# The experts' first layer computed by channel, with W1 read from DRAM for each tile

## The chip, the cores and the metric

The kernel runs on one core of a Trainium2 chip. The metric is the device time of one execution in microseconds; the kernel before was timed in three runs, and one further execution was profiled.

## The reference, cut

A small language-model tower: a token embedding, one attention block of a recurrent kind (the first 360 us of the kernel; the change does not touch it), and a mixture of experts in which each token goes to one expert. Only the last matters here. B x T = 2048 tokens, C = 256 channels, E = 8 experts, H = 512 hidden units:

```
x = layernorm(h).reshape(-1, 256)                 # 2048 x 256
gates = softmax((x @ w_red) @ wg_n.T)             # 2048 x 8
scores, idx = gates.max(1), gates.argmax(1)
h1 = gelu(x @ W1[idx] + b1[idx])                  # the expert's 256 -> 512
o  = (h1 @ W2[idx] + b2[idx]) * scores            # the expert's 512 -> 256
return h + o
```

All of it is float32.

## The kernel before, in words

Each engine has its own instruction stream (`sp`, `pool`, `act`, `dve`, `pe` in the code), and semaphores are the only thing that orders one against another. The experts' stage works as follows.

VectorE sorts the tokens by expert: `place` is each token's row in a sorted array, `owner` the expert of each of the 23 tiles of 128 rows (`SORTED` = 16 + 8 - 1; some tiles are partly empty). GpSimd scatters the rows to `sorted_x` in DRAM (L324, 16 indirect DMAs). After that a loop runs over the 23 tiles, on all engines at once, two buffers each (`b` is q % 2). For tile q:

- SP loads the 128 x 256 rows `x_s` (L245, L249).
- `up_x` (L1191): TensorE turns them into `x_sT`, channels on partitions; ScalarE copies that out of PSUM (`copy_x`, L471).
- `up_h` (L1202): two matmuls with `x_sT` as the weights and 512 columns of W1 moving give 128 tokens x 512 hidden.
- `pre` (L770): VectorE adds the bias, which lies in SBUF as a full row on each partition; `gelu_h` (L475): ScalarE's gelu.
- `turn_h` (L1210): TensorE turns the four 128 x 128 blocks; `copy_h` (L479): ScalarE copies them out as `hT`.
- `down_h` (L1219): four matmuls with `hT` as the weights and 256 columns of W2 moving; `result` (L776): VectorE copies the rows out; SP stores them to `sorted_o` (L253).

After the loop GpSimd gathers the rows back (L330, 16 indirect DMAs), VectorE adds them to the result (L796), and SP writes the output.

W1, W2 and the bias of all eight experts lie in SBUF; SP loads them ahead of the stage (L239 to L241, 16 loads of 512 KB and one of 2 MB). Which expert's weights a matmul reads is a register, loaded from `owner` on TensorE and on VectorE. TensorE's order within a tile is `turn_h(q)`, `up_h(q+1)`, `up_x(q+2)`, `down_h(q)`. The loops are hardware loops of two tiles a turn (`Fori` over `PAIRS`), with the first and last tiles written out.

Of the kernel before, what the change touches and what calls it, by code (L numbers as in the profile page):

```python
# [26 lines left out]
FN = FT * 128  # L27

ROUTE = """wgsq wgsum wgmax wginv lg2 topi topf count scan_t more start tiles end base passed start2 place place2 place3 owner owner2 esum score""".split()
SORTED = TILES + E - 1  # L30
PAIRS = (SORTED - 2) // 2
# [33 lines left out]
def build(nc, table, tokens, tok_bias, consts, W, w1, w2, a1, a2, v1, v2, g1, g2, w_red, wg, W1, b1, W2, b2, sorted_x, sorted_o, out):  # L65
    ctx = ExitStack()
    with ctx:
# [88 lines left out]
        W1_sb = carve(E * 2 * HID)  # L156
        W2_sb = carve(E * HC * C)
        b1_sb = carve(E * HID)
# [10 lines left out]
        h_pre = [carve(HID) for _ in range(2)]  # L169
        h_act = [carve(HID) for _ in range(2)]  # L170
# [13 lines left out]
        zero_ok cleared ffn_set wexp_in tot_ps place_u owner_u scattered xs_in0 xs_in1 xsT_ps xsT_ok h_ps pre_ok act_ok hT_ps  # L184
        hT_ok o2_ps o2_ok o_out0 o_out1 back_in0 back_in1 back_in2 back_in3 final_ok out_done""".split()
# [31 lines left out]
        @block.sync  # L217
        def _(sp):
            sp.dma_start(bias_rows, tok_bias[:, :]).then_inc(s["bias_in"], 16)
            sp.dma_start(all_consts, consts[:, :]).then_inc(s["consts_in"], 16)  # L220
            sp.dma_start(w_sb["k"], W[1]).then_inc(s["wk_in"], 16)
            sp.dma_start(w_sb["r"], W[0]).then_inc(s["wr_in"], 16)
            sp.dma_start(w_sb["v"], W[2]).then_inc(s["weights_in"], 16)
            for dst, src in ((v1_sb, v1), (w1_sb, w1), (a1_sb, a1), (g1_sb, g1)):
                sp.dma_start(dst, src[:, :, :]).then_inc(s["weights_in"], 16)
            for dst, src, rows in ((w2_sb, w2, 65), (a2_sb, a2, 128), (v2_sb, v2, 33), (g2_sb, g2, 128)):
                sp.dma_start(dst[0:rows, :], src[:, :]).then_inc(s["weights_in"], 16)
            sp.dma_start(w_sb["o"], W[3]).then_inc(s["weights_in"], 16)

            sp.wait_ge(s["zero_ok"], 1)  # L230
            sp.dma_start(sorted_x.rearrange("(q p) c -> p q c", p=128),
                         zero_row.unsqueeze(1).broadcast_to([128, SORTED, C])).then_inc(s["cleared"], 16)

            sp.wait_ge(s["slab_ok"], SLABS)
            sp.dma_start(wred_sb, w_red[:, :, :]).then_inc(s["ffn_in"], 16)
            sp.dma_start(wg_sb[0:E, :], wg[:, :]).then_inc(s["ffn_in"], 16)
            sp.dma_start(b2_sb[0:E, :], b2[:, :]).then_inc(s["ffn_in"], 16)
            for e in range(E):
                sp.dma_start(W1_sb[:, e * 2 * HID:(e + 1) * 2 * HID], W1[e]).then_inc(s["wexp_in"], 16)  # L239
                sp.dma_start(W2_sb[:, e * HC * C:(e + 1) * HC * C], W2[e]).then_inc(s["wexp_in"], 16)  # L240
            sp.dma_start(b1_sb, b1[:, :]).then_inc(s["wexp_in"], 16)  # L241

            sp.wait_ge(s["scattered"], 16 * TILES)
            for q in range(2):
                sp.dma_start(x_s[q], sorted_x[q * 128:(q + 1) * 128, :]).then_inc(s[f"xs_in{q}"], 16)  # L245

            def load(q, b):
                sp.wait_ge(s["xsT_ps"], q - 1)
                sp.dma_start(x_s[b], sorted_x[bass.ds(q * 128, 128), :]).then_inc(s[f"xs_in{b}"], 16)  # L249

            def store(q, b):
                sp.wait_ge(s["o2_ok"], q + 1)
                sp.dma_start(sorted_o[bass.ds(q * 128, 128), :], o_s[b]).then_inc(s[f"o_out{b}"], 16)  # L253

            load(2, 0)
            load(3, 1)
            with sp.Fori(1, PAIRS) as j:
                for b in range(2):
                    load(2 * j + b + 2, b)
                    store(2 * j + b - 2, b)  # L260
            for q in range(2 * PAIRS, SORTED + 2):
                if q + 2 < SORTED:
                    load(q + 2, q % 2)
                store(q - 2, q % 2)
# [70 lines left out]
        def _(act):  # L335
# [131 lines left out]
            def copy_x(q, b):  # L467
                act.wait_ge(s["xsT_ps"], q + 1)
                if not isinstance(q, int) or q >= 2:
# [3 lines left out]
            def gelu_h(q, b):  # L473
                act.wait_ge(s["pre_ok"], q + 1)
                nc.scalar.activation(h_act[b], h_pre[b], ACT.Gelu).then_inc(s["act_ok"], 1)  # L475

            def copy_h(q, b):
                act.wait_ge(s["hT_ps"], q + 1)
                nc.scalar.copy(hT[b], ps[:, 4 + b, :].rearrange("p (a t) -> p a t", a=HC)).then_inc(s["hT_ok"], 1)  # L479

            def act_tile(q, b, more=2):
                copy_h(q, b)
                if more == 2:
                    copy_x(q + 2, b)
                if more:
                    gelu_h(q + 1, 1 - b)

            copy_x(0, 0)
            copy_x(1, 1)
            gelu_h(0, 0)  # L490
            act_tile(0, 0)
            act_tile(1, 1)
            with act.Fori(1, PAIRS) as j:
                for b in range(2):
                    act_tile(2 * j + b, b)
            for q in range(2 * PAIRS, SORTED):
                act_tile(q, q % 2, min(2, SORTED - 1 - q))

        @block.vector
        def _(dve):  # L500
# [266 lines left out]
            def pre(q, b):  # L767
                e = dve.value_load(owner[0:1, bass.ds(q, 1)], min_val=0, max_val=E - 1)
                dve.wait_ge(s["h_ps"], q + 1)
                V.tensor_tensor(h_pre[b], ps[:, 2 + b, :], b1_sb[:, bass.ds(e * HID, HID)], ALU.add).then_inc(s["pre_ok"], 1)  # L770

            def result(q, b):
                dve.wait_ge(s["o2_ps"], q + 1)
                if not isinstance(q, int) or q >= 2:
                    dve.wait_ge(s[f"o_out{b}"], 16 * (q // 2) if isinstance(q, int) else (q - b) * 8)
                V.tensor_copy(o_s[b], ps[:, 6 + b, 0:C]).then_inc(s["o2_ok"], 1)  # L776

            dve.wait_ge(s["wexp_in"], 16 * (2 * E + 1))
            dve.wait_ge(s["owner_u"], 1)
            pre(0, 0)  # L780
            pre(1, 1)
            result(0, 0)
            pre(2, 0)
            result(1, 1)
            with dve.Fori(1, PAIRS) as j:
                for b in range(2):
                    q = 2 * j + b
                    pre(q + 1, 1 - b)
                    result(q, b)
            for q in range(2 * PAIRS, SORTED):  # L790
                if q + 1 < SORTED:
                    pre(q + 1, 1 - q % 2)
                result(q, q % 2)
# [6 lines left out]
        def _(pe):  # L800
# [383 lines left out]
            pe.wait_ge(s["wexp_in"], 16 * (2 * E + 1))  # L1184

            def up_x(q, b):
                pe.wait_ge(s[f"xs_in{b}"], 16 * (q // 2 + 1) if isinstance(q, int) else (q - b) * 8 + 16)
                if not isinstance(q, int) or q >= 2:
# [5 lines left out]
            def owner_of(q):  # L1194
                return pe.value_load(owner[0:1, bass.ds(q, 1)], min_val=0, max_val=E - 1)

            def up_h(q, b, e):
                pe.wait_ge(s["xsT_ok"], q + 1)
                if not isinstance(q, int) or q >= 2:
                    pe.wait_ge(s["pre_ok"], q - 1)  # L1200
                for p in range(2):
                    last = mm(ps[:, 2 + b, :], x_sT[b][:, p, :], W1_sb[:, bass.ds(e * (2 * HID) + p * HID, HID)], start=p == 0, stop=p == 1)  # L1202
                last.then_inc(s["h_ps"], 1)

            def turn_h(q, b):
                pe.wait_ge(s["act_ok"], q + 1)
                if not isinstance(q, int) or q >= 2:
                    pe.wait_ge(s["hT_ok"], q - 1)
                for m in range(HC):
                    last = nc.tensor.transpose(ps[:, 4 + b, m * 128:(m + 1) * 128], h_act[b][:, m * 128:(m + 1) * 128], ident)  # L1210
                last.then_inc(s["hT_ps"], 1)

            def down_h(q, b):
                e = owner_of(q)
                pe.wait_ge(s["hT_ok"], q + 1)
                if not isinstance(q, int) or q >= 2:
# [6 lines left out]

            def pe_tile(q, b, more=2):

                if more:
                    e = owner_of(q + 1)
                turn_h(q, b)
                if more:
                    up_h(q + 1, 1 - b, e)  # L1230
                if more == 2:
                    up_x(q + 2, b)
                down_h(q, b)

            up_x(0, 0)
            up_x(1, 1)
            up_h(0, 0, owner_of(0))
            pe_tile(0, 0)
            pe_tile(1, 1)
            with pe.Fori(1, PAIRS) as j:  # L1240
                for b in range(2):
                    pe_tile(2 * j + b, b)
            for q in range(2 * PAIRS, SORTED):
                pe_tile(q, q % 2, min(2, SORTED - 1 - q))
# [63 lines left out]
```

## Time and profile before

| | us |
|---|---|
| median of 3 runs | 553.35 (552.35 to 556.78) |
| the profiled execution, its own time | 551.42 |
| its span, first to last instruction | 549.6 |
| TensorE matmul busy | 448.7 (82%) |
| TensorE weight loads busy | 331.5 (60%) |
| VectorE busy | 287.8 (52%) |
| ScalarE busy | 213.8 (39%) |
| GpSimd busy | 158.5 (29%) |

Busy shares are averages over the whole span, in which the attention takes about two thirds; the experts' tiles run from 417.6 us (first tile of rows asked for) to 521.9 us (last one stored). PE is TensorE's matmuls, PEld its weight loads, which overlap them. A float32 matmul stands in the trace as two passes, a turn as one, and each pass has its weight load. A matmul's end in the trace is modelled; the distance from one start to the next is the better measure of what a pass costs.

### The profile page before, as it was taken

The page shows a single profiled execution, that of the slowest core. Times are in us where ns is not written, and L with a number is a line of the kernel's source. Part 1 is how long each engine was busy: PE and PEld are TensorE (multiplying, and loading weights), DVE is VectorE, ACT ScalarE, POOL GpSimd, SP SyncE. Part 2 cuts the span into 40 slices and gives each one's busy share as a digit, 9 for nine tenths or more (in the row PEclk, how much of TensorE's full clock was granted, in tenths as well). Part 3 has the DMA queues.
Part 4 walks back from the last instruction along what each step waited for, and adds up shares of the span by engine and source line. Part 5 has one row for each costly group of instructions (what it writes and reads, how often), then busy time and mean ns, then how long its engine had stood idle before and what let it go on. Part 6 is the DMA issues. An engine that isn't in the chain of part 4 may idle for free.

```text
span 549.6 us, 23374 instructions
## 1 busy us (share of the span) xinstructions
PE 448.7 (82%) x10547; PEld 331.5 (60%) x10548; DVE 287.8 (52%) x657; ACT 213.8 (39%) x420; POOL 158.5 (29%) x141
## 2 busy tenths in 40 slices
PE   0487998999999999999998968559287999999700
PEld 0356686787787886877877767445143667667500
DVE  2567784865875967858767541251642222222222
ACT  0294743745736537447355110125001334334200
POOL 4736142431523443324224130100172000000073
PEclk9998998999999999999999875769555999999955
DMA  8700000000000000000000000049532121121145
GB/s 287 267 8 3 4 5 4 4 5 6 4 5 4 5 5 4 5 5 4 5 4 5 4 5 4 2 143 413 220 105 76 49 67 61 63 67 57 39 134 172
DMA packets 18789, 31.96 MB, mean 58 GB/s; under 512 B 2576, under 2 KB 14346, under 8 KB 18570
## 3 DMA queue, kind: packets, MB, share of 16 engines
q1 hardware_dynamic: 16362, 24.25, 12.5%
q0 software_dynamic: 2336, 6.30, 3.7%
q8 instruction: 81, 1.33, 1.0%
q14 instruction: 10, 0.08, 0.1%
HBM read 20.32 MB, written 10.22 MB: 56 GB/s over the span
## 4 chain that ended last, share of the span: by engine, by line
PE 69%; DVE 12%; POOL 7%; DMA 4%; issue 4%; ACT 3%; POOLq 0%; DVEq 0%; ACTq 0%
PE ps L1202 8%; PE ps L1219 7%; PE ps L819 6%; PE ps L812 5%; PE ps L922 3%; POOL sorted_x L324 3%; POOL arena L330 3%; PE ps L824 2%; DVE arena L525 2%; PE ps L1210 2%; PE ps L831 2%; PE ps L1060 2%; PE ps L898 1%; PE ps L1156 1%; PE ps L863 1%
## 5 line engine op out<-in xcount | busy, mean ns | idle before, releaser
L525 DVE SCALAR_TENSOR_TENSOR arena<-arena 128x256 f32<-128x256 f32 x96 | 48.8, 558 | 7.0 <-PE ps L863 6.0
L330 POOL DMA_INDIRECT arena<-sorted_o,arena x16 | 15.7, 983 | 110.6 <-DMA sorted_o<-arena 106.0
L1202 PE MATMUL ps<-arena 128*128 x92 | 44.8, 611 | 0.3 <-ACT arena L471 0.3
L1219 PE MATMUL ps<-arena 128*128 x184 | 43.6, 380 | 0.8 <-ACT arena L479 0.8
L770 DVE TENSOR_TENSOR arena<-ps,arena 128x512 f32<-128x512 f32 x23 | 15.9, 692 | 47.8 <-PE ps L1202 47.8
L819 PE MATMUL ps<-arena 128*128 128x256 f32 x128 | 36.6, 435 | 1.0 <-ACT arena L449 0.8
L812 PE MATMUL ps<-arena 128*128 128x256 f32 x128 | 35.3, 424 | 2.6 <-DVE arena L525 2.6
L1219 PEld LDWEIGHTS ps<-arena 128*128 128x128 f32 x184 | 33.2, 190 | 5.0 <-issue 1.5
L471 ACT COPY arena<-ps 128x256 f32<-128x256 f32 x23 | 8.6, 373 | 58.8 <-PE ps L1191 58.7
L812 PEld LDWEIGHTS ps<-arena 128*128 128x128 f32 x128 | 25.8, 211 | 7.8 <-issue 2.9
L819 PEld LDWEIGHTS ps<-arena 128*128 128x128 f32 x128 | 26.1, 214 | 6.7 <-issue 1.8
L324 POOL DMA_INDIRECT sorted_x<-arena x16 | 15.6, 975 | 43.5 <-DVE arena L744 39.0
L291 POOL TENSOR_TENSOR arena<-arena 128x512 f32<-128x512 f32 x8 | 8.4, 1044 | 65.2 <-ACT arena L374 65.2
L776 DVE COPY arena<-ps 128x256 f32<-128x256 f32 x23 | 9.8, 424 | 28.4 <-PE ps L1219 28.4
L1202 PEld LDWEIGHTS ps<-arena 128*128 128x128 f32 x92 | 16.2, 196 | 12.2 <-issue 12.2
L310 POOL TENSOR_TENSOR arena<-arena 128x512 f32<-128x512 f32 x8 | 10.2, 1278 | 44.0 <-ACT arena L401 43.9
L659 DVE TENSOR_TENSOR arena<-ps,arena 128x512 f32<-128x512 f32 x8 | 5.5, 692 | 33.1 <-PE ps L819 33.1
L842 PE MATMUL ps<-arena 128*128 128x128 f32 x32 | 5.7, 303 | 20.5 <-ACT arena L351 18.9
L479 ACT COPY arena<-ps 128x512 f32<-128x512 f32 x23 | 13.5, 587 | 20.6 <-PE ps L1210 20.6
L313 POOL TENSOR_TENSOR arena<-arena 128x512 f32<-128x512 f32 x8 | 10.2, 1270 | 37.5 <-DVE arena L653 37.5
L824 PE MATMUL ps<-arena 65*128 65x256 f32 (+1 forms) x64 | 18.9, 420 | 0.0
L475 ACT ACTIVATE arena<-arena 128x512 f32<-128x512 f32 x23 | 14.5, 630 | 10.2 <-DVE arena L770 10.2
(265 smaller groups left out, 1086.5 us busy)
## 6 DMA issues: line engine op xcount, KB each, us to landing
arena<-W SPq DMA_DIRECT2D x16, 512.0 KB, 9.5
sorted_x<-arena SPq DMA_DIRECT2D x1, 2944.0 KB, 14.3
arena<-sorted_x SPq DMA_DIRECT2D x23, 128.0 KB, 2.0
sorted_o<-arena SPq DMA_DIRECT2D x23, 128.0 KB, 1.7
arena<-b SPq DMA_DIRECT2D x1, 2048.0 KB, 20.3
out<-arena SPq DMA_DIRECT2D x16, 128.0 KB, 2.6
arena<-W SPq DMA_DIRECT2D x4, 256.0 KB, 6.0
arena<-consts SPq DMA_DIRECT2D x1, 738.5 KB, 5.6
```

The lines of the kernel that those rows point to most:

```text
L324: pool.indirect_dma_start(out=sorted_x[:, :], out_offset=bass.IndirectOffsetOnAxis(ap=place[:, t:t + 1], axis=0), in_=xn2[:, t, :], in_off ...
L330: pool.indirect_dma_start(out=back[:, t, :], out_offset=None, in_=sorted_o[:, :], in_offset=bass.IndirectOffsetOnAxis(ap=place[:, t:t + 1] ...
L475: nc.scalar.activation(h_act[b], h_pre[b], ACT.Gelu).then_inc(s["act_ok"], 1)
L479: nc.scalar.copy(hT[b], ps[:, 4 + b, :].rearrange("p (a t) -> p a t", a=HC)).then_inc(s["hT_ok"], 1)
L525: last = V.scalar_tensor_tensor(out=mix[j % 3][:, p, :], in0=xx[:, p].rearrange("p b t -> p (b t)"), scalar=mixed_by[MIXES[j]][:, p:p + 1] ...
L770: V.tensor_tensor(h_pre[b], ps[:, 2 + b, :], b1_sb[:, bass.ds(e * HID, HID)], ALU.add).then_inc(s["pre_ok"], 1)
L812: last = mul(pair(ps[:, bank, :], h2), w[:, kt, h2 * 128:(h2 + 1) * 128], src[:, kt, :], start=kt == 0, stop=kt == 1)
L819: last = mul(ps[:, bank, c * C:(c + 1) * C], src[:, kt, c * 128:(c + 1) * 128], w[:, kt, :], start=kt == 0, stop=kt == 1)
L824: last = mul(ps[:, bank, c * C:(c + 1) * C], src[0:rows, c * 128:(c + 1) * 128], w[0:rows, :], start=True, stop=True)
L922: last = mul(ps[quarter(b), bank, u * 2 * L:(u + 1) * 2 * L], chunk(src, h // 2, c)[half(hp), quarter(b)], ar[par][half(hp), h // 2, c, b, ...
L1202: last = mm(ps[:, 2 + b, :], x_sT[b][:, p, :], W1_sb[:, bass.ds(e * (2 * HID) + p * HID, HID)], start=p == 0, stop=p == 1)
L1219: last = mm(ps[:, 6 + b, 0:C], hT[b][:, m, :], W2_sb[:, bass.ds(e * (HC * C) + m * C, C)], start=m == 0, stop=m == HC - 1)
```

## The change

`up_h` swaps its operands: blocks of 128 hidden units of W1 become the weights and the turned rows `x_sT` move, 128 columns at a time, in eight matmuls. The result has hidden units on partitions and tokens along the row, which is what `down_h` takes, so `turn_h` and `copy_h` are gone and the gelu writes `hT` itself. The bias is then one value per partition and block; it is stored behind W1's rows and broadcast along the row by `pre`. W1 with its bias, 4112 bytes a partition, is no longer kept for all experts: SP reads the tile's owner into a register and loads that expert's W1 into one of three buffers (`WB`), as soon as `pre` of three tiles back is done. All loops are written out.

```diff
+WB = 3
...
-        W1_sb = carve(E * 2 * HID)
+        W1_s = [carve(2 * HID + HC) for _ in range(WB)]
...
-                sp.dma_start(W1_sb[:, e * 2 * HID:(e + 1) * 2 * HID], W1[e]).then_inc(s["wexp_in"], 16)
                 sp.dma_start(W2_sb[:, e * HC * C:(e + 1) * HC * C], W2[e]).then_inc(s["wexp_in"], 16)
-            sp.dma_start(b1_sb, b1[:, :]).then_inc(s["wexp_in"], 16)
+            def load_w(q):
+                if q >= WB:
+                    sp.wait_ge(s["pre_ok"], q - WB + 1)
+                e = sp.value_load(owner[0:1, q:q + 1], min_val=0, max_val=E - 1)
+                sp.dma_start(W1_s[q % WB], W1[bass.ds(e, 1)].rearrange("e p x -> (e p) x")).then_inc(s[f"w1_in{q % WB}"], 16)
...
+            sp.wait_ge(s["owner_u"], 1)
+            for q in range(WB):
+                load_w(q)
             sp.wait_ge(s["scattered"], 16 * TILES)
+            load_x(0)
+            load_x(1)
+            load_x(2)
+            load_x(3)
+            for q in range(SORTED):
+                if q + 1 + WB < SORTED and q:
+                    load_w(q + 1 + WB)
+                elif not q:
+                    load_w(WB)
+                    load_w(WB + 1)
+                if q + 4 < SORTED:
+                    load_x(q + 4)
                 sp.wait_ge(s["o2_ok"], q + 1)
+                sp.dma_start(sorted_o[q * 128:(q + 1) * 128, :], o_s[q % 2]).then_inc(s[f"o_out{q % 2}"], 16)
...
+                nc.scalar.activation(hT[q % 2], h_pre[q % 2], ACT.Gelu).then_inc(s["act_ok"], 1)
+            copy_x(0)
+            copy_x(1)
+            gelu_h(0)
+            for q in range(SORTED):
+                if q + 2 < SORTED:
+                    copy_x(q + 2)
+                if q + 1 < SORTED:
+                    gelu_h(q + 1)
...
-                V.tensor_tensor(h_pre[b], ps[:, 2 + b, :], b1_sb[:, bass.ds(e * HID, HID)], ALU.add).then_inc(s["pre_ok"], 1)
+                V.tensor_tensor(h_pre[b], ps[:, 2 + b, :].rearrange("p (m t) -> p m t", m=HC),
+                                W1_s[q % WB][:, 2 * HID:2 * HID + HC].unsqueeze(2).broadcast_to([128, HC, 128]), ALU.add).then_inc(s["pre_ok"], 1)
...
+                pe.wait_ge(s[f"w1_in{q % WB}"], 16 * (q // WB + 1))
                 pe.wait_ge(s["xsT_ok"], q + 1)
-                for p in range(2):
-                    last = mm(ps[:, 2 + b, :], x_sT[b][:, p, :], W1_sb[:, bass.ds(e * (2 * HID) + p * HID, HID)], start=p == 0, stop=p == 1)
+                for m in range(HC):
+                    for p in range(2):
+                        last = mm(ps[:, 2 + b, m * 128:(m + 1) * 128], W1_s[q % WB][:, p * HID + m * 128:p * HID + (m + 1) * 128], x_sT[b][:, p, :],
+                                  start=p == 0, stop=p == 1)
...
+            up_x(0)
+            up_x(1)
+            up_h(0)
+            for q in range(SORTED):
+                if q + 1 < SORTED:
+                    up_h(q + 1)
+                if q + 2 < SORTED:
+                    up_x(q + 2)
+                down_h(q)
```

TensorE's order in one middle tile before, from the turns (L1210) by `up_h` (L1202), `up_x` (L1191) and the owner's load (L1195) to the first step of `down_h` (L1219); the brackets name the semaphores that a step waits for:

```order
L1210 MATMUL ps<-arena 128x128 [waits hT_ok,act_ok]
L1210 MATMUL ps<-arena 128x128 x3
L1198 REGISTER_ALU
L1202 ISA [waits pre_ok,xsT_ok]
L1202 MATMUL ps<-arena 128x512
L1202 ISA
L1202 MATMUL ps<-arena 128x512
L1191 MATMUL ps<-arena 128x128 [waits xsT_ok,xs_in1]
L1191 MATMUL ps<-arena 128x128
L1195 TENSOR_LOAD arena
L1195 ISA x2
L1219 ISA [waits o2_ok,hT_ok]
```

And the same place now, with `up_h` at L1185, `up_x` at L1174 and `down_h` at L1196:

```order
L1185 MATMUL ps<-arena 128x128 [waits pre_ok,xsT_ok,w1_in0]
L1185 MATMUL ps<-arena 128x128 x7
L1174 MATMUL ps<-arena 128x128 [waits xsT_ok,xs_in0]
L1174 MATMUL ps<-arena 128x128
L1191 TENSOR_LOAD arena
L1191 ISA x2
L1196 ISA [waits o2_ok,act_ok]
L1196 MATMUL ps<-arena 128x256
```

The turns have left; the wait for the gelu (`act_ok`), which stood at the head of the tile, stands at `down_h` behind `up_h` of the next tile; a wait for the weights (`w1_in`) is new at `up_h`.

SP's queue in a middle tile before, a load of rows (L249) and a store (L253):

```order
L249 ISA [waits xsT_ps]
L249 DMA arena<-sorted_x 128x256
L252 REGISTER_ALU
L253 ISA [waits o2_ok]
L253 DMA sorted_o<-arena 128x256
```

And now, with the owner's load (L242) and the load of W1 (L243) ahead of them:

```order
L242 TENSOR_LOAD arena [waits pre_ok]
L242 ISA x2
L243 ISA
L243 DMA arena<-W 128x1028
L248 DMA arena<-sorted_x 128x256 [waits xsT_ps]
L267 DMA sorted_o<-arena 128x256 [waits o2_ok]
```

The load of rows and the store now stand behind SP's wait for `pre` and behind the load of W1.

## Rows read from the trace of the kernel before

**Rows 1.** The chain of waits, experts' stage: start us, us, what.
```profile
415.18 2.41 DMA sorted_x<-arena
...
421.15 3.46 PE ps L1202 x4
...
424.75 0.70 DVE arena L770
...
425.48 0.64 ACT arena L475
...
426.17 0.66 PE ps L1210 x4
...
434.59 0.44 PE ps L1210 x4
435.03 1.72 PE ps L1202 x4
436.75 0.22 PE ps L1191 x2
436.97 1.73 PE ps L1219 x8
438.70 0.44 PE ps L1210 x4
...
516.44 0.51 PE ps L1210 x4
...
516.97 0.59 ACT arena L479
...
517.71 2.00 PE ps L1219 x8
...
522.18 0.97 POOL arena L330
```
**Rows 2.** By stretch: busy us of PE, PEld, DVE, ACT, POOL; PEclk, DMA share, GB/s.
```profile
396.00:417.60 21.60, 18.45 (x48) 9.52 (x48) 9.63 (x22) 0.00 (x0) 15.58 (x16) 0.50 0.28 97
434.59:512.56 77.97, 77.97 (x345) 53.98 (x343) 21.20 (x38) 30.23 (x57) 0.00 (x0) 1.00 0.19 61
```
**Rows 3.** The page's costliest groups: busy us, mean ns of one, idle before.
```profile
L770 DVE TENSOR_TENSOR arena<-ps,arena 128x512 f32<-128x512 f32 x23 | 15.9, 692 | 47.8 <-PE ps L1202 47.8
...
L479 ACT COPY arena<-ps 128x512 f32<-128x512 f32 x23 | 13.5, 587 | 20.6 <-PE ps L1210 20.6
```
**Rows 4.** Timeline of TensorE in the attention, matmuls (PE) and weight loads (PEld).
```profile
111.53 0.38 PE L893 MATMUL ps<-arena 128*128 128x128 f32 x2
111.75 0.60 PE L892 MATMUL ps<-arena 128*128 128x256 f32 x2
...
113.19 0.97 PEld L903 LDWEIGHTS ps<-arena 128*128 128x128 f32 x8
```
**Rows 5.** Groups of weight loads over the whole kernel, columns as in rows 3.
```profile
L903 PEld LDWEIGHTS ps<-arena 128*128 128x128 f32 x64 | 7.7, 191 | 0.7 <-DVE arena L574 0.4
```
**Rows 6.** DMA from 363.4 to 394 us in 40 slices; then issues, median us to landing.
```profile
GB/s 0 21 49 203 343 380 418 386 402 412 412 412 407 418 407 418 412 423 418 428 396 412 418 402 418 402 412 412 412 402 578 380 386 428 514 386 193 21 32 0
...
arena<-W SPq DMA_DIRECT2D x16, 512.0 KB, 9.5
arena<-sorted_x SPq DMA_DIRECT2D x23, 128.0 KB, 2.0
```
**Rows 7.** Timeline: issues on SP's queue, and VectorE writing the owner table.
```profile
372.48 1.05 SPq L240 DMA_DIRECT2D arena<-W  x1
...
395.63 0.18 DVE L751 CAST arena<-arena 128x23 uint32<-128x23 f32 x1
...
437.16 0.35 SPq L249 DMA_DIRECT2D arena<-sorted_x  x1
```
**Rows 8.** TensorE's gaps without a releaser: us in total, times, longest.
```profile
PE ps L1060 <- issue: 1.6, 1, 1.6
...
PE ps L967 <- issue: 0.8, 2, 0.4
```

More of the change, by code:

```diff
@@ L27 @@
 FN = FT * 128
+WB = 3
 ROUTE = """wgsq wgsum wgmax wginv lg2 topi topf count scan_t more start tiles end base passed start2 place place2 place3 owner owner2 esum score""".split()
 SORTED = TILES + E - 1
-PAIRS = (SORTED - 2) // 2
 DECAY = -0.6065306597126334
@@ L62, in turns, with build @@
                 yield step, turn + ahead
-def build(nc, table, tokens, tok_bias, consts, W, w1, w2, a1, a2, v1, v2, g1, g2, w_red, wg, W1, b1, W2, b2, sorted_x, sorted_o, out):
+def build(nc, table, tokens, tok_bias, consts, W, w1, w2, a1, a2, v1, v2, g1, g2, w_red, wg, W1, W2, b2, sorted_x, sorted_o, out):
     ctx = ExitStack()
@@ L155, in build @@
         b2_sb = carve(C)
-        W1_sb = carve(E * 2 * HID)
+        W1_s = [carve(2 * HID + HC) for _ in range(WB)]
         W2_sb = carve(E * HC * C)
-        b1_sb = carve(E * HID)
         ones_sb = carve(128)
@@ L168, in build @@
         x_sT = [carve(2, 128) for _ in range(2)]
-        h_pre = [carve(HID) for _ in range(2)]
-        h_act = [carve(HID) for _ in range(2)]
+        h_pre = [carve(HC, 128) for _ in range(2)]
         hT = [carve(HC, 128) for _ in range(2)]
@@ L183, in build @@
         red_ps red_ok wgsd_ok wgn_ok wgT_ps wgT_ok lg2_ps topv_ok onehot_ok dif_ok exp_ok picked_ok pT_ps pT_ok b2_ps b2_ok
-        zero_ok cleared ffn_set wexp_in tot_ps place_u owner_u scattered xs_in0 xs_in1 xsT_ps xsT_ok h_ps pre_ok act_ok hT_ps
-        hT_ok o2_ps o2_ok o_out0 o_out1 back_in0 back_in1 back_in2 back_in3 final_ok out_done""".split()
+        zero_ok cleared ffn_set wexp_in tot_ps place_u owner_u scattered xs_in0 xs_in1 xsT_ps xsT_ok h_ps pre_ok act_ok w1_in0 w1_in1 w1_in2
+        o2_ps o2_ok o_out0 o_out1 back_in0 back_in1 back_in2 back_in3 final_ok out_done""".split()
         s = {n: sem(n) for n in names}
@@ L238, in _ @@
             for e in range(E):
-                sp.dma_start(W1_sb[:, e * 2 * HID:(e + 1) * 2 * HID], W1[e]).then_inc(s["wexp_in"], 16)
                 sp.dma_start(W2_sb[:, e * HC * C:(e + 1) * HC * C], W2[e]).then_inc(s["wexp_in"], 16)
-            sp.dma_start(b1_sb, b1[:, :]).then_inc(s["wexp_in"], 16)
-            sp.wait_ge(s["scattered"], 16 * TILES)
[L244 to L249, printed above, removed]
@@ L251, in store @@
-            def store(q, b):
-                sp.wait_ge(s["o2_ok"], q + 1)
[L253 to L264, printed above, removed]
+            def load_w(q):
[3 more added lines that the diff above has]
+                sp.dma_start(W1_s[q % WB], W1[bass.ds(e, 1)].rearrange("e p x -> (e p) x")).then_inc(s[f"w1_in{q % WB}"], 16)
@@ new lines, in load_x @@
+            def load_x(q):
+                if q >= 2:
+                    sp.wait_ge(s["xsT_ps"], q - 1)
+                sp.dma_start(x_s[q % 2], sorted_x[q * 128:(q + 1) * 128, :]).then_inc(s[f"xs_in{q % 2}"], 16)
+            sp.wait_ge(s["owner_u"], 1)
+            for q in range(WB):
+                load_w(q)
+            sp.wait_ge(s["scattered"], 16 * TILES)
+            load_x(0)
[10 more added lines that the diff above has]
+                    load_x(q + 4)
+                sp.wait_ge(s["o2_ok"], q + 1)
+                sp.dma_start(sorted_o[q * 128:(q + 1) * 128, :], o_s[q % 2]).then_inc(s[f"o_out{q % 2}"], 16)
@@ L465, in _, with copy_x, gelu_h @@
             nc.scalar.activation(ex, ex, ACT.Exp).then_inc(s["exp_ok"], 1)
-            def copy_x(q, b):
+            def copy_x(q):
+                b = q % 2
                 act.wait_ge(s["xsT_ps"], q + 1)
-                if not isinstance(q, int) or q >= 2:
+                if q >= 2:
                     act.wait_ge(s["h_ps"], q - 1)
                 nc.scalar.copy(x_sT[b], ps[:, b, 0:256].rearrange("p (a t) -> p a t", a=2)).then_inc(s["xsT_ok"], 1)
-            def gelu_h(q, b):
+            def gelu_h(q):
                 act.wait_ge(s["pre_ok"], q + 1)
[L475 to L497, printed above, removed]
+                nc.scalar.activation(hT[q % 2], h_pre[q % 2], ACT.Gelu).then_inc(s["act_ok"], 1)
[7 more added lines that the diff above has]
+                    gelu_h(q + 1)
         @block.vector
@@ L765, in _, with pre, result @@
                 V.tensor_tensor(res[:, t, :], ps[:, 4 + t % 2, 0:C], res[:, t, :], ALU.add).then_inc(s["b2_ok"], 1)
-            def pre(q, b):
-                e = dve.value_load(owner[0:1, bass.ds(q, 1)], min_val=0, max_val=E - 1)
+            def pre(q):
+                b = q % 2
                 dve.wait_ge(s["h_ps"], q + 1)
-                V.tensor_tensor(h_pre[b], ps[:, 2 + b, :], b1_sb[:, bass.ds(e * HID, HID)], ALU.add).then_inc(s["pre_ok"], 1)
-            def result(q, b):
+                V.tensor_tensor(h_pre[b], ps[:, 2 + b, :].rearrange("p (m t) -> p m t", m=HC),
+                                W1_s[q % WB][:, 2 * HID:2 * HID + HC].unsqueeze(2).broadcast_to([128, HC, 128]), ALU.add).then_inc(s["pre_ok"], 1)
+            def result(q):
+                b = q % 2
                 dve.wait_ge(s["o2_ps"], q + 1)
-                if not isinstance(q, int) or q >= 2:
-                    dve.wait_ge(s[f"o_out{b}"], 16 * (q // 2) if isinstance(q, int) else (q - b) * 8)
+                if q >= 2:
+                    dve.wait_ge(s[f"o_out{b}"], 16 * (q // 2))
                 V.tensor_copy(o_s[b], ps[:, 6 + b, 0:C]).then_inc(s["o2_ok"], 1)
[L778 to L790, printed above, removed]
+            pre(0)
+            for q in range(SORTED):
                 if q + 1 < SORTED:
-                    pre(q + 1, 1 - q % 2)
-                result(q, q % 2)
+                    pre(q + 1)
+                result(q)
             for t in range(TILES):
@@ L1183, in _, with up_x @@
             pe.wait_ge(s["b2_ok"], TILES)
[L1184 to L1188, printed above, removed]
+            pe.wait_ge(s["wexp_in"], 16 * E)
+            def up_x(q):
+                b = q % 2
+                pe.wait_ge(s[f"xs_in{b}"], 16 * (q // 2 + 1))
+                if q >= 2:
                     pe.wait_ge(s["xsT_ok"], q - 1)
@@ L1192, in up_x, with up_h, down_h @@
                 last.then_inc(s["xsT_ps"], 1)
-            def owner_of(q):
-                return pe.value_load(owner[0:1, bass.ds(q, 1)], min_val=0, max_val=E - 1)
-            def up_h(q, b, e):
+            def up_h(q):
+                b = q % 2
+                pe.wait_ge(s[f"w1_in{q % WB}"], 16 * (q // WB + 1))
                 pe.wait_ge(s["xsT_ok"], q + 1)
-                if not isinstance(q, int) or q >= 2:
+                if q >= 2:
                     pe.wait_ge(s["pre_ok"], q - 1)
-                for p in range(2):
-                    last = mm(ps[:, 2 + b, :], x_sT[b][:, p, :], W1_sb[:, bass.ds(e * (2 * HID) + p * HID, HID)], start=p == 0, stop=p == 1)
+                for m in range(HC):
+                    for p in range(2):
+                        last = mm(ps[:, 2 + b, m * 128:(m + 1) * 128], W1_s[q % WB][:, p * HID + m * 128:p * HID + (m + 1) * 128], x_sT[b][:, p, :],
+                                  start=p == 0, stop=p == 1)
                 last.then_inc(s["h_ps"], 1)
-            def turn_h(q, b):
+            def down_h(q):
+                b = q % 2
+                e = pe.value_load(owner[0:1, q:q + 1], min_val=0, max_val=E - 1)
                 pe.wait_ge(s["act_ok"], q + 1)
[L1207 to L1216, printed above, removed]
+                if q >= 2:
                     pe.wait_ge(s["o2_ok"], q - 1)
@@ L1222, in _ @@
             pe.wait_ge(s["owner_u"], 1)
[L1224 to L1244, printed above, removed]
+            up_x(0)
+            up_x(1)
+            up_h(0)
+            for q in range(SORTED):
+                if q + 1 < SORTED:
[3 more added lines that the diff above has]
+                down_h(q)
 def kernel(**inputs):
@@ L1293 @@
         "w_red": two(a["L0_ffn_w_red"]), "wg": a["L0_ffn_wg"],
-        "W1": np.ascontiguousarray(a["L0_ffn_W1"].reshape(E, 2, 128, HID).transpose(0, 2, 1, 3)),
-        "b1": np.ascontiguousarray(np.broadcast_to(a["L0_ffn_b1"].reshape(1, E * HID), (128, E * HID))),
+        "W1": np.concatenate([a["L0_ffn_W1"].reshape(E, 2, 128, HID).transpose(0, 2, 1, 3).reshape(E, 128, 2 * HID),
+                              a["L0_ffn_b1"].reshape(E, HC, 128).transpose(0, 2, 1)], axis=2),
         "W2": np.ascontiguousarray(a["L0_ffn_W2"].reshape(E, HC, 128, C).transpose(0, 2, 1, 3)),
```

## The prediction

> **What bounds the kernel now.** I read the chain of waits first, over the experts' stage alone, because the page's shares are averages over stages with different limits. From 424.61 us on (421.15 + 3.46) the chain hardly leaves TensorE, and one tile repeats to the hundredth [rows 1]: the turns of `turn_h` 0.44 us, `up_h` 1.72, `up_x` 0.22, `down_h` 1.73, then the next tile's turns. That is 4.11 us, the distance from 434.59 to 438.70. The reader is to see that the four pieces add up to the whole period, so no other engine has a part in it. The table by stretches says the same: between 434.59 and 512.56 TensorE is busy 77.97 of 77.97 us, VectorE 21.20, ScalarE 30.23, the DMA engines 0.19 of their time, at a granted clock of 1.00 [rows 2]. So in this stage TensorE's time counts one for one, and ScalarE's and VectorE's count only where TensorE stands still for them. It does so twice: at the first tile, where after `up_h` it waits for VectorE's bias (to 425.45) and ScalarE's gelu (to 426.12) and starts the turns at 426.17; and at the last, where the turns end at 516.95, ScalarE copies for 0.59 and `down_h` begins at 517.71 [rows 1].
>
> **The turns go.** `turn_h` leaves TensorE, with its copy `copy_h` on ScalarE. In a middle tile that is 0.44 us of the period, all of it on the path [rows 1]. ScalarE's copies (23 of 587 ns) are hidden in the middle and cost 0.59 at the end [rows 1, 3].
>
> **`up_h` in blocks.** Before, two matmuls of 512 columns stand in the trace as four passes of 0.43 us; now eight matmuls of 128 columns will stand as sixteen passes. The columns streamed are the same, 2048 in all, so by streaming alone it stays at 1.72 us, 0.1075 a pass. What is new is sixteen weight loads of 128 columns instead of four, and only 128 columns of streaming to hide each. The trace has three near cases at full clock. In the attention's line 893 two passes of 128 columns with untransposed fp32 weights start at 111.53 and the next matmul starts at 111.75: 0.110 a pass, loads included [rows 4]. In line 903, where a pass streams 2 columns and nothing can hide, eight loads take 0.97 us; with the last one's 0.19 off, seven steps of 0.111 [rows 4]. And the 64 loads of that line occupy 7.7 us over the kernel, 0.120 each with their ends [rows 5]. I take 0.110, since line 893 has the very shape of the new passes: 16 x 0.110 = 1.76 us, with 1.72 (streaming alone) and 16 x 0.120 = 1.92 as ends. A new middle tile is then 1.76 + 0.22 + 1.73 = 3.71 us, from 3.67 to 3.87.
>
> A rule of the Trainium skill speaks against this. Its page "TensorE: Matmul & The Clock Gate", section "Back-to-back issue gap", says that in a stream of weight loads and matmuls both set the spacing, and gives some 81 ns a matmul at 128 columns where streaming alone has 56. By that ratio, as an estimate, a pass would cost 0.1075 x 81/56 = 0.155 us, `up_h` 2.49, a tile 4.44, and the change would come out near 558 us. Line 893 does not show that surcharge: its pair takes 0.22, not 0.31.
>
> **The order, first and last tile.** `up_h(1)` now follows `up_h(0)` directly, and `down_h(0)` asks for the gelu only after `up_h(1)` and `up_x(2)`, 1.98 us later; the gelu is there 1.56 us after the end of `up_h(0)` (424.61 to 426.17) [rows 1]. So the start's stall is covered. At the end `down_h(22)` comes after `down_h(21)`, 1.73 us after `up_h(22)`: covered too, with 0.17 us to spare. If that cover fails it costs a few tenths, once. In the middle the gelu has 0.22 + 1.73 + 1.76 + 0.22 us, over twice what it needs; VectorE's `pre` is 692 ns, and its whole work 21.20 of 77.97 us [rows 2, 3]. `pre` gets a bias broadcast along the row in place of a stored row; I leave its time, and even twice 692 ns would fit.
>
> **The weights from DRAM.** A tile's 514 KB go out on SP's queue when `pre(q+1)` is done, 0.84 us after `up_h(q+1)` ends (424.61 to 425.45 [rows 1]), and are wanted three starts later: 3 x 3.71 - 1.76 - 0.84 = 8.5 us. SP also reads the owner into a register and issues; an issue takes 0.35 us as a rule and 1.05 behind a full queue [rows 7], so some 7.5 us remain at worst. The trace has no lone load of this size. Bounds: a 128 KB tile of rows lands in 2.0 us, and the other 386 KB (395,000 bytes) at the 412 GB/s of the big loads add 0.96, together 3.0; the 512 KB loads of before, sixteen in a row, took 9.5 [rows 6]. I take 3.0, as the queue holds one or two transfers here: the stage moves 61 GB/s now [rows 2], the new load adds 526,000 bytes in 3.71 us, 142 GB/s, and the 203 together are half of what the queue has shown. Behind the waiting SP stand `load_x(q+4)`, wanted by `up_x` two tiles on, and the store of tile q, which has the longest time of all. With 3.0 us none is late, and I cost this at nothing on the path; at 9.5 it is a rival below. The first three loads start at the owner's table (395.81 us [rows 7]) and run beside the scatter, which ends at 417.59 [rows 1]; DMA is 0.28 busy there [rows 2]. That the loads ahead of the stage shrink by 6 MB gains nothing: their traffic has run out before 394 [rows 6], and nobody waited for it.
>
> **The written-out loop.** TensorE loses one of two owner loads, two register computations and the branch, all of it beside its matmuls. Straight code can starve: in the attention, all straight, the trace has gaps with no releaser, the largest group 1.6 us and the next 0.8 for two, over thousands of matmuls [rows 8]. Over 23 tiles I take nothing, at most 1 us.
>
> **The sum.** Before, from the end of `up_h(0)` at 424.61 to the end of `down_h(22)` at 519.71: 95.1 us. Now 21 middle tiles x 3.71 = 77.9, then `up_h(22)` and `down_h(21)` 1.76 + 1.73 = 3.5, then `down_h(22)` 2.00 as now: 83.4. The gain is 11.7 us. What lies ahead (the first `up_h` included, 3.46 us in place of 1.72 on the same work up to there) and what follows (store, gathers, output) stays. The profiled execution, 551.42 us with a span of 549.6, would take 539.7; it lies 1.93 below the median of the runs, so in median terms 553.35 - 11.7 = 541.6 us.
>
> **Rivals.**
> 1. *The loads do not hide* behind 128 columns: a pass costs load plus streaming, 0.111 + 0.1075 = 0.218, `up_h` 3.49, a tile 5.44. 22 x 1.73 = 38 us more: 580, slower. It decides from 0.143 us a pass, where 22 x 16 x 0.033 eats 11.7 us. For it: in line 903 a load's record lasts 0.19 us, longer than a pass streams. Against it: line 893 pays 0.110, and `turn_h`'s own passes have 128 columns and one load each and run at 0.44 / 4 = 0.11. Hidden by half, a pass costs the mean of 0.110 and 0.218, 0.164, a tile 4.57: 22 x 0.86 = 19 more, 561. Chance 0.05 for the whole, 0.02 for the half. The page's ratio above lies close to the half.
> 2. *The weights come late.* At 9.5 us a landing, three tiles take 9.5 + 1.05 + 1.76 + 0.84 = 13.2, a tile 4.39: 21 x 0.68 = 14.3 more, 556; the gain is used up at 9.1 us. For it stands only the row of the queued loads. Chance 0.06.
> 3. *Fetching of straight code*: one gap of 0.4 us a tile would cost 22 x 0.4 = 8.8: 550.4. Chance 0.04.
> 4. *The gelu's way is on the path after all*, TensorE waiting some 0.3 us in each tile: 22 x 0.3 = 6.6, 548. Nothing in the rows is for it but ScalarE's order, in which `copy_x(q+2)` stands ahead of `gelu_h(q+1)`. Chance 0.03.
>
> **How the numbers follow.** The forecast has 0.80. Its own spread: 0.9 us below (passes at 0.1075), 3.5 above (0.120), and executions from 1.0 below the median to 3.4 above: 538.8 to 547.5, which is also the range for 8 in 10, since the rivals' 0.20 may stay outside. A measurement of this kernel tells about 1% (5.5 us) from no change. Faster by more: the forecast and the mild ends of rivals 2 and 4, 0.84. Within 1%: rival 3 and the rest of rivals 2 and 4, 0.09. Slower: rival 1, both forms, 0.07.
>
> **What would show it.** Right: a tile period near 3.71 us with TensorE never idle between the first `up_h` and the last `down_h`; sixteen passes of `up_h` at 0.110; no row with TensorE waiting for a weight load; landings near 3 us; the gathers starting near 510.5 in place of 522.2 [rows 1]. Wrong: passes at 0.14 or more (rival 1), TensorE's first `up_h` pass idle behind DMA in every tile (rival 2), gaps without releaser (3), or idle before `down_h` behind ScalarE (4).

## The result, and the profile after

The changed kernel took 543.02 us (median of 10 runs, 536.44 to 550.23) against 555.2 us of the kernel before (10 runs, 549.29 to 560.22). The ratio is 0.979, with a 95% interval of 0.974 to 0.985: of 555.2 us that is 11.5 us less, 8.4 to 14.7. The forecast was 11.7 us less and 541.6 us. Executions of one kernel differ by some per cent, so every ratio here is taken over the fast executions alone, and the profiles of e2 and e8 are of slow ones.

The chain of waits of the changed kernel, which lists in order of time the work that ended last, over the experts' stage (start us, us, what; `up_x` is L1174, `up_h` L1185, `down_h` L1196):

```profile
417.45 1.09 PE ps L1174 x4
...
418.67 5.17 PE ps L1185 x32
423.84 0.22 PE ps L1174 x2
424.06 1.73 PE ps L1196 x8
425.79 1.78 PE ps L1185 x16
427.57 0.22 PE ps L1174 x2
427.79 1.73 PE ps L1196 x8
429.52 1.78 PE ps L1185 x16
431.30 0.22 PE ps L1174 x2
431.52 0.32 issue
431.84 1.99 PE ps L1196 x8
...
501.02 1.78 PE ps L1185 x16
502.81 3.55 PE ps L1196 x16
...
```

The turns and ScalarE's copy are no longer in it. A middle tile is 1.78 + 0.22 + 1.73 = 3.73 us (425.79 to 429.52) where it was 4.11 [rows 1]. No wait is left at the start: `up_h(0)` and `up_h(1)` run as one piece of 32 passes, and `down_h(0)` follows without a gap. At the end `down_h(21)` and `down_h(22)` run as one piece of 16. Before, the same places in the chain were the first turn of the rows, the turns ahead of the third `up_h`, and those ahead of the last:

```profile
419.78 1.10 PE ps L1191 x4
...
430.49 0.44 PE ps L1210 x4
...
512.56 0.44 PE ps L1210 x4
```

From the first turn of the rows to the last pass of `down_h` the stage takes 506.36 - 417.45 = 88.9 us; before it took 519.71 - 419.78 = 99.9. That is 11.0 us. The start, up to the third `up_h`, takes 8.34 in place of 10.71 us; the 20 periods from there to the last `up_h` take 75.23 (425.79 to 501.02) in place of 82.07; the rest takes 5.34 in place of 7.15. So the middle gives 6.8 us and the two ends, with their own turns, 2.4 and 1.8. At 4.10 and 3.73 us a period the middle would give 20 x 0.37 = 7.4; the missing 0.6 is the gap at 431.52 with the slower `down_h` behind it.

The spans differ by more, 549.6 against 535.9. Of the 13.7 us, 11.0 lie in the stage, 2.3 ahead of it, where TensorE's work was not changed, and 0.4 behind it: the stage begins at 417.45 here, at 419.78 before, and elsewhere between 417.4 and 424.0 in most profiles below, of either kernel. The attention does not run equally long twice, so I compare stages wherever the question is one of a few us.

The same stretch by engines, with granted clock, DMA share and GB/s:

```profile
417.00:424.00 7.00, 6.42 (x39) 5.98 (x40) 0.81 (x2) 2.66 (x4) 0.00 (x0) 0.68 0.18 52
424.00:505.50 81.50, 81.18 (x558) 76.14 (x557) 24.45 (x44) 21.70 (x43) 0.00 (x0) 1.00 0.66 195
```

TensorE is busy 81.18 of 81.50 us; the missing 0.32 is the one gap of the chain at 431.52. Against [rows 2] its weight loads rose from 53.98 of 77.97 us to 76.14 of 81.50, ScalarE fell from 30.23 to 21.70 us in these two stretches, and the share of the DMA engines went from 0.19 to 0.66. The groups of the page (busy us, mean ns of one) and the landings:

```profile
L1185 PE MATMUL ps<-arena 128*128 128x128 f32 x368 | 46.1, 280 | 0.1
...
L1196 PE MATMUL ps<-arena 128*128 x184 | 43.6, 380 | 0.3 <-issue 0.3
...
L761 DVE TENSOR_TENSOR arena<-ps,arena 128x512 f32<-128x512 f32 x23 | 15.9, 692 | 35.9 <-PE ps L1185 35.9
...
arena<-W SPq DMA_DIRECT2D x23, 514.0 KB, 3.9
...
arena<-sorted_x SPq DMA_DIRECT2D x23, 128.0 KB, 3.9
sorted_o<-arena SPq DMA_DIRECT2D x23, 128.0 KB, 3.6
```

`pre` with its broadcast bias takes 692 ns, to the nanosecond what it took [rows 3]. No idle time of `up_h` has a DMA behind it. But a weight load lands in 3.9 us, not 3.0, and the tiles of rows, which stand behind it in SP's queue, need 3.9 instead of 2.0 [rows 6].

### The profile page after: what moved, and what is told of

It is laid out like the page before. It is cut to its first block, busy times and chain, and to the rows that moved or that the text cites. A ratio compares the mean times of both kernels' runs of the same rounds, so it can differ in the third digit from the quotient of the medians.

```text
span 535.9 us, 23307 instructions
## 1 busy us (share of the span) xinstructions
PE 440.1 (82%) x10731; PEld 348.3 (65%) x10731; DVE 286.4 (53%) x656; ACT 200.4 (37%) x397; POOL 158.8 (30%) x141
## 4 chain that ended last, share of the span: by engine, by line
PE 70%; DVE 11%; POOL 7%; issue 4%; DMA 4%; ACT 4%; POOLq 0%; DVEq 0%; ACTq 0%
PE ps L1185 8%; PE ps L1196 7%; PE ps L801 6%; PE ps L794 6%; PE ps L904 3%; POOL sorted_x L327 3%; POOL arena L333 3%; PE ps L806 2%; PE ps L1042 2%; PE ps L813 2%; DVE arena L516 1%; PE ps L880 1%; PE ps L1138 1%; PE ps L972 1%; PE ps L845 1%
## 5 line engine op out<-in xcount | busy, mean ns | idle before, releaser
L516 DVE SCALAR_TENSOR_TENSOR arena<-arena 128x256 f32<-128x256 f32 x96 | 47.5, 544 | 6.0 <-PE ps L845 5.0
L1185 PEld LDWEIGHTS ps<-arena 128*128 128x128 f32 x368 | 45.8, 197 | 1.6 <-issue 0.5
L1185 PE MATMUL ps<-arena 128*128 128x128 f32 x368 | 46.1, 280 | 0.1
L1196 PE MATMUL ps<-arena 128*128 x184 | 43.6, 380 | 0.3 <-issue 0.3
L1196 PEld LDWEIGHTS ps<-arena 128*128 128x128 f32 x184 | 33.2, 190 | 4.3 <-issue 0.8
L801 PEld LDWEIGHTS ps<-arena 128*128 128x128 f32 x128 | 26.4, 216 | 6.9 <-issue 1.8
L794 PEld LDWEIGHTS ps<-arena 128*128 128x128 f32 x128 | 25.2, 206 | 7.6 <-issue 2.9
L824 PE MATMUL ps<-arena 128*128 128x128 f32 x32 | 5.7, 303 | 20.1 <-ACT arena L354 17.6
L279 POOL DMA_INDIRECT arena<-table,arena x16 | 16.1, 1006 | 8.6 <-issue 4.6
L824 PEld LDWEIGHTS ps<-arena 128*128 128x128 f32 x32 | 3.7, 150 | 22.8 <-issue 22.8
```

Of the source, the lines that this page charges most:

```text
L279: pool.indirect_dma_start(out=res[:, t, :], out_offset=None, in_=table[:, :], in_offset=bass.IndirectOffsetOnAxis(ap=ids[:, t:t + 1], axis ...
L516: last = V.scalar_tensor_tensor(out=mix[j % 3][:, p, :], in0=xx[:, p].rearrange("p b t -> p (b t)"), scalar=mixed_by[MIXES[j]][:, p:p + 1] ...
L794: last = mul(pair(ps[:, bank, :], h2), w[:, kt, h2 * 128:(h2 + 1) * 128], src[:, kt, :], start=kt == 0, stop=kt == 1)
L801: last = mul(ps[:, bank, c * C:(c + 1) * C], src[:, kt, c * 128:(c + 1) * 128], w[:, kt, :], start=kt == 0, stop=kt == 1)
L1185: last = mm(ps[:, 2 + b, m * 128:(m + 1) * 128], W1_s[q % WB][:, p * HID + m * 128:p * HID + (m + 1) * 128], x_sT[b][:, p, :], start=p == ...
L1196: last = mm(ps[:, 6 + b, 0:C], hT[b][:, m, :], W2_sb[:, bass.ds(e * (HC * C) + m * C, C)], start=m == 0, stop=m == HC - 1)
```

## The experiments

My theory: the gain is TensorE's own time, the four turns of a tile (0.44 us, less the 0.06 that `up_h`'s sixteen short passes cost more than its four long ones), with the two stalls at the ends. Rivals: the written-out loops gave it (register work and branches gone); or it has to do with where W1 lies; and for the steps of the sum, that loads of weights or landings are nearer to the path than I took them. Stages, first turn to last `down_h` pass:

| kernel | stage, us | period, us | ratio to before (95%) |
|---|---|---|---|
| before | 99.9 | 4.10 | |
| changed (again) | 88.5 | 3.73 | 0.975 (0.967 to 0.983) |
| e1 loops written out only | 99.9 | 4.10 | 0.998 (0.993 to 1.003) |
| e2 idle turns put back | 98.5 | 4.17 | 0.999 (0.993 to 1.005) |
| e4 W1 in SBUF | 88.3 | 3.73 | 0.978 (0.970 to 0.986) |
| e3 half columns | 135.9 | 5.47 | 1.066 (1.059 to 1.074) |
| e5 two buffers | 91.3 | 3.73 to 5.2 | 0.975 (0.966 to 0.985) |
| e6 one buffer | 192.9 | 7.4 to 9.3 | (one run, 643.43 us) |
| e7 bias apart | 89.4 | 3.73 | 0.977 (0.970 to 0.985) |
| e8 kept busy | 89.8 | 3.73 | 1.006 (1.002 to 1.009) |

**The changed kernel again.** No edit. 

> The changed kernel once more, beside the others on the same chip. By every theory 0.975 to 0.985 of the kernel before, a tile period of 3.73 us.

Measured 0.975 and a period of 3.73. The stage, 422.76 to 511.26 us, has none of the gap of the first profile: 88.5 us, 11.4 below before.

**e1, only the loops written out**, the edit to the kernel before:

```diff
-            with pe.Fori(1, PAIRS) as j:
+            for j in range(1, PAIRS):
```

and the same on `sp`, `act` and `dve`. 

> The kernel before with its loops over the tiles written out and nothing else changed. Turns theory (the gain is TensorE's four turns a tile, and the two stalls at the ends): register work and the branch ran beside the matmuls, so the period stays 4.11 us and the time within 0.5% of before. Loop theory (registers, branch and the loop's set-up cost the time): period under 4.0 us and a good part of the 12 us gained, 0.98 to 0.99.

Its chain of waits, in a middle tile:

```profile
451.11 0.44 PE ps L1210 x4
451.54 1.72 PE ps L1202 x4
453.26 0.22 PE ps L1191 x2
453.48 1.73 PE ps L1219 x8
455.21 0.44 PE ps L1210 x4
```

Piece by piece the tile of [rows 1], and the stage is the same to a tenth. The loop theory falls: registers and branches were done beside the matmuls, for without the loops no piece is shorter.

**e2, idle turns put back**, the edit to the changed kernel:

```diff
+                for m in range(HC):
+                    nc.tensor.transpose(ps[:, 4 + q % 2, m * 128:(m + 1) * 128], cst["before"], ident)
                 if q + 1 < SORTED:
                     up_h(q + 1)
```

> The changed kernel with four idle turns a tile of a constant 128 x 128 block put back on TensorE, at the place of the old ones, with no wait and no reader; results unchanged. Turns theory: 0.44 us a tile comes back, period 4.17 us, 23 x 0.44 = 10 us over the changed kernel, 0.995 to 1.0 of before (the stalls at the ends stay away). If something else than TensorE's own time set the period (the copy on ScalarE, the waits between the engines), the turns hide and the period stays near 3.73.

Its chain of waits (the idle turns are L1205):

```profile
445.30 0.44 PE ps L1205 x4
445.73 1.79 PE ps L1185 x16
447.52 0.22 PE ps L1174 x2
447.74 1.73 PE ps L1196 x8
449.47 0.44 PE ps L1205 x4
```

4.17 us as forecast, the stage 10.0 us over the changed kernel's 88.5, and the kernel's time back at that of before. With nobody waiting for them and with ScalarE's copy still away, the turns cost what they cost in the old kernel. This run and e1 show the cause from both sides. The middle tiles ran at a granted clock of 1.00, as the changed kernel's do. The 1.4 us by which this stage is still below that of before are what the new order saves at the two ends, some 2.8 us, less 20 periods that are 0.07 longer (4.17 against 4.10).

**e4, W1 in SBUF**: eight buffers filled ahead of the stage, `W1_s[q % E]` read in tile q (so the first layer takes expert q mod 8 and not the owner, and the output is not the reference's), no `load_w`:

```diff
-        W1_s = [carve(2 * HID + HC) for _ in range(WB)]
+        W1_s = [carve(2 * HID + HC) for _ in range(E)]
...
+                sp.dma_start(W1_s[e], W1[e]).then_inc(s["wexp_in"], 16)
```

> The changed kernel with W1 and its bias for all eight experts in SBUF, loaded ahead of the stage as before; no load per tile. A tile takes the expert of its number (q mod 8) in place of its owner in the first layer, so the output is not the reference's. Turns theory: the loads from DRAM cost nothing, period 3.73 us, time within 0.5% of the changed kernel. Weights theory (the loads per tile delay something: the rows, the stores, the first tiles): 2 us or more faster than the changed kernel.

The stage is 88.3 us against 88.5, the ratio the changed kernel's. Its landings:

```profile
arena<-sorted_x SPq DMA_DIRECT2D x23, 128.0 KB, 2.0
sorted_o<-arena SPq DMA_DIRECT2D x23, 128.0 KB, 1.7
```

The rows land in 2.0 us again and the stores in 1.7. So the loads from DRAM do delay the rows and stores by 1.9 us each, and that costs nothing that the stage shows. Neither does the first layer gain by where W1 lies.

**e3, half columns**, to see what sets a pass's time:

```diff
-                    for p in range(2):
-                        last = mm(ps[:, 2 + b, m * 128:(m + 1) * 128], W1_s[...], x_sT[b][:, p, :], start=p == 0, stop=p == 1)
+                    for c in range(0, 128, 64):
+                        for p in range(2):
+                            last = mm(ps[:, 2 + b, m * 128 + c:m * 128 + c + 64], W1_s[...], x_sT[b][:, p, c:c + 64], start=p == 0, stop=p == 1)
```

> The changed kernel with each matmul of the first layer split into two of 64 moving columns: the same columns streamed, twice the weight loads, 32 in a tile. Load theory (a pass costs the larger of its load, some 0.11 us, and its streaming, so 128 columns just cover a load): the pass stays at 0.11, the layer takes 32 x 0.111 = 3.55 us, the period 5.50, 23 x 1.77 = 41 us more than the changed kernel, about 1.05 of before. Streaming theory (loads hide whatever the length): passes of 0.055, period 3.73. Sum theory (load and streaming add up where they are of like size): passes of 0.16, period 7.2.

Its chain (`up_h` is L1186 here):

```profile
448.62 3.52 PE ps L1186 x32
452.13 0.22 PE ps L1174 x2
452.36 1.73 PE ps L1197 x8
454.09 3.52 PE ps L1186 x32
```

32 passes in 3.52 us are 0.110 each, although each streams half as much. The load theory holds for these lengths: a pass costs the larger of its weight load and its streaming. One load (0.110) costs about what streaming 128 fp32 columns does (0.1075), so the changed kernel's passes stand at that edge: 1.78 / 16 = 0.111. The whole run came out slower than expected, 1.066 against about 1.05, and the stage 47.4 us over the changed kernel's and not 41. The rest is the clock: from 425 to 443 us TensorE was busy for 18.00 of 18.00 us at a granted clock of 0.50, and the first two `up_h` took 13.89 us, where two later ones take 7.04. In the changed kernel the clock had risen 4 to 5 us into the stage, here after 20.

**e5, two buffers, and e6, one buffer** for W1: `WB = 2` and `WB = 1`. 

> The changed kernel with two buffers for W1 in place of three. From the end of a tile's first layer to the next use of its buffer: 2 x 3.73 - 1.78 = 5.68 us, of which 0.84 go to the bias add and some 0.8 to SP's register load and issue; 4.0 remain for a landing that the changed kernel's trace has at 3.9 us median, among transfers of rows. Turns theory: still no wait or a few tenths in some tiles, 0 to 3 us over the changed kernel. Weights theory (the load is already near the edge with three buffers): TensorE waits in most tiles, period over 4 us.

Where TensorE stood idle behind a weight load, over the whole kernel (us in total, times, longest), with two buffers and with one:

```profile
PE ps L1185 <- DMA arena<-W: 1.3, 1, 1.3
```

```profile
PE ps L1185 <- DMA arena<-W: 66.6, 22, 5.1
```

Two buffers lose 2.8 us in the stage (91.3 against 88.5), about half of it at the third tile, the rest in steps of 0.05 to 0.3 us in many others: the upper end of what was expected, and too little for the times to show.

> The changed kernel with one buffer for W1, so that each load stands on the path alone: period = first layer 1.78 + bias add 0.84 + SP 0.8 + landing. With a lone landing of 3.0 us (my estimate) 6.4 us, a loss of 23 x 2.7 = 62 us; with the 3.9 of the changed kernel's median 7.3 us, 82 us. The difference between the two says what a load costs by itself and what it owes to its neighbours.

That was too low: a period takes 8.4 us in the mean, and the one run took 643.43 us, some 102 over the changed kernel. Two turns of its chain of waits, and a stretch by engines:

```profile
445.57 3.79 PE ps L1185 x16
449.39 0.70 DVE arena L761
450.11 0.27 SPq L242
450.41 0.15 SPq L242
...
450.81 3.67 DMA arena<-W
...
454.53 3.66 PE ps L1185 x16
```

```profile
440.00:600.00 160.00, 103.69 (x498) 91.25 (x497) 21.77 (x39) 18.46 (x39) 0.00 (x0) 0.81 0.30 93
```

The load takes 3.7 us in the median (3.49 to 4.36) even alone in the queue but for rows and stores, SP's register work and issue 0.7 (449.39 + 0.70 to 450.81). What I had not counted is `up_h` itself: behind the waits it took from 2.07 to 3.80 us, 3.1 in the mean, in place of 1.78. TensorE stood idle for 2 to 5 us ahead of each, and the granted clock went back and forth between 0.50 and 1.00, 0.81 over the stretch. So in most tiles a late weight load was paid twice, in waiting and in the passes after it.

**e7, bias apart**: the bias of all experts in SBUF, W1 without it.

```diff
-                                W1_s[q % WB][:, 2 * HID:2 * HID + HC].unsqueeze(2).broadcast_to([128, HC, 128]), ALU.add)
+                                b1_sb[:, bass.ds(e * HC, HC)].unsqueeze(2).broadcast_to([128, HC, 128]), ALU.add)
```

> The changed kernel with the bias of all experts in SBUF (32 values a partition) and W1's rows loaded as 4096 bytes in place of 4112; VectorE picks the expert's bias by register. In the changed kernel's trace a packet of 4112 bytes takes 0.233 us, in the kernel before one of 4096 took 0.167. If the 16 bytes over make the packet dear, it falls back to 0.167 and the landing by some 0.5 us; if the traffic beside it does, it stays near 0.23. The time is the changed kernel's within 0.5% either way, since no tile waits for its weights.

```profile
arena<-W SPq DMA_DIRECT2D x31, 512.0 KB, 4.0
...
arena<-sorted_x SPq DMA_DIRECT2D x23, 128.0 KB, 3.8
```

The row's 31 loads include the eight of W2; the 20 loads of W1 between 424 and 505 us land in 3.9 us in the median, as in the changed kernel. A packet of the stage takes 0.21 us in the mean against 0.23, and 0.16 in the median in both; the mean is nearer to 0.23 than to the 0.167 expected for the other case. So the 16 bytes over 4096 are not what makes the load slow. Nor is it the traffic beside it, in the main: in e6, with 93 GB/s in place of 195, the landing is still 3.7. What those 3.7 us are made of, no run here shows.

**e8, kept busy.** e6 showed what TensorE's clock costs, and the changed kernel still begins its stage at the lower one. So a matmul that nobody reads was put behind each of the 16 bias matmuls ahead of the stage:

```diff
+                mm(ps[:, 7, 0:128], cst["before"], ident, start=True, stop=True)
```

> The changed kernel with one idle matmul of 128 x 128 by 128 columns (two passes, nobody reads them) behind each of the 16 bias matmuls that TensorE does while the scatter runs, where the changed kernel's trace has a granted clock of 0.50 from 398 us until 5 us into the experts' stage. If the added work raises the clock, the first two tiles run at full speed: the four turns 0.55 in place of 1.09 us, the first two first layers 3.6 in place of 5.2, the stage from its first turn to the last second-layer pass 86.3 in place of 88.5 us, 0.4% of the kernel and too little for the times to show. If it does not, the bias matmuls take 16 x 0.43 = 7 us longer, end some 5 us after the scatter, and the kernel is 1% slower than the changed one.

It failed, and by more than expected. One of the pairs in the timeline (the bias matmul is L1164, the idle one L1165), and the stretch by engines:

```profile
415.55 0.80 PE L1165 MATMUL ps<-arena 128*128 128x128 f32 x2
416.27 1.22 PE L1164 MATMUL ps<-arena 8*128 8x256 f32 x2
417.42 0.80 PE L1165 MATMUL ps<-arena 128*128 128x128 f32 x2
```

```profile
414.00:444.00 30.00, 30.00 (x66) 15.84 (x64) 7.29 (x17) 0.00 (x0) 10.32 (x11) 0.50 0.23 83
```

TensorE counts as busy for all of the 30 us, and the granted clock is 0.50 throughout. A pair takes 1.87 us (415.55 to 417.42); alone the 32 passes of the bias took 14.6 us before, 0.91 a matmul. So each idle matmul cost about 0.96 us and not 0.43, and the 16 of them some 15 us; about 2 of these fall where TensorE had waited for rows, so the stage begins some 13 us late: 1.006 of before where the changed kernel has 0.975 to 0.979. This is no way to a faster kernel, and none of the other runs points to one.

## Why the prediction was right, and the step that it mis-sized

- **What bounds the stage.** Right, and shown from both sides: e1 leaves the turns in and gains nothing; e2 puts them back, with nobody waiting for them, and loses 10.0 of the 11.4 us again.
- **The passes of `up_h`.** Taken at 0.110 us, measured 0.111: 1.78 us in place of 1.76. The rival of loads that do not hide is out. In e3 a pass of 64 columns took 0.110 us, where half of 0.1075 for streaming alone would be 0.054. The Trainium skill ("TensorE: Matmul & The Clock Gate", section "Back-to-back issue gap") says that in a stream of loads and matmuls both set the spacing, and gives some 81 ns a matmul at 128 columns where streaming alone has 56. The first e3 bears out; the ratio the changed kernel does not, with 0.111 to 0.1075 at 128 columns. The same page of the Trainium skill, section "LDWEIGHTS (loading the stationary operand)", gives a load its number of columns / 1.2 in ns, by which 128 columns take an estimated 107 ns. The spacing of 0.110 us in e3 is close to it; the record of a single load in the changed kernel is longer, 0.197 us in the mean.
- **The two ends.** Right: no wait at the first tile, none at the last, where the two last `down_h` took 3.55 us and I had 1.73 + 2.00. The two ends gave 2.4 and 1.8 us of the 11.0.
- **The landing.** This step was mis-sized: 3.0 us forecast, 3.9 measured, and 3.7 with little beside it in e6. The 2.0 us of a small tile plus the bytes at the queue's best rate was too hopeful. Behind it the rows' landing nearly doubled, which the prediction did not foresee. None of it reached the path, because the three buffers leave some 7.5 us for a landing, twice what it took. With two, some 4.0 are left, and e5 lost 2.8 us; with one, the whole landing is on the path (e6).
- **Rival 2's price.** 14 us for loads that come late counted the wait alone. In e6 the passes behind the waits took longer too, 3.1 us an `up_h` in place of 1.78, so the price was probably too low; no run has three buffers and late loads.
- **The written-out loop.** Taken at nothing to 1 us. One gap without releaser shows in the first profile, 0.32 us and 0.26 more in the `down_h` after it (1.99 for 1.73), none in the second, and two in e8's, 0.52 and 0.63 us. All three stand ahead of a `down_h` whose owner register TensorE read late or slowly: in the first profile the read began at 430.96 us, 0.88 us ahead of the matmul that needs it, where the next tile's began 1.64 ahead (434.19 for 435.83); in e8's the two reads took 0.61 and 0.51 us, where nearly all others take 0.30. What held the reads up, no run shows, so the fetching of rival 3 stays possible, at a small part of its price.
- **The sum.** 11.7 us forecast; the stage gained 11.0 and 11.4, the runs 11.5 (8.4 to 14.7). The interval of the times is wide, so it is the stage that bears the forecast out. The 1.4 us between 541.6 and the measured 543.02 are no more than the shift of the kernel before, whose median was 553.35 in three runs and 555.2 in ten.
- **The range.** Its bounds do not follow from its terms: 0.9 and 1.0 below 541.6 and 3.5 and 3.4 above give 539.7 to 548.5, not 538.8 to 547.5. The result lies in both.

## What to carry to other kernels

Where TensorE's pieces add up to the whole period, as they did here, a turn between two layers is worth its full time (0.44 us a tile in e2), and computing the first layer with its weights as the stationary operand yields the layout that the second needs. Look then whether a pass streams at least as long as a weight load takes: in fp32, 128 columns just about did, and at 64 the same layer took twice as long (3.52 us against 1.78). Moving the weights from SBUF to a load per tile was free with three buffers, which leave twice a landing's time; two leave about one landing and cost 2.8 us, and one costs the wait and, after most waits, the clock as well.

## What the runs showed of the hardware that was not expected

- TensorE fully busy by the table, 30.00 of 30.00 us, and yet at a granted clock of 0.50 (e8), in a stretch of 8-row and 128-row matmuls in turn; a 128-column fp32 matmul between the 8-row ones cost about 0.96 us there.
- TensorE fully busy, 18.00 of 18.00 us, at a granted clock of 0.50 also in e3, where it ran matmuls of 64 columns over all 128 rows; there the clock was up only 20 us into the stage.
- A 514 KB load landed in 3.7 us in the median with few others beside it (e6), and behind it in the same queue a 128 KB load took 3.9 us in place of 2.0 (e4 and the changed kernel).
